# Finished states kept in a landing buffer of their own and added to the inputs one unit later, the transposed state kept in the candidate's tile, and the first two units reordered

### Which function is being tuned?

```python
h = x                                    # x: (16, 512, 256), adj: (512, 512)
for _ in range(3):
    a_in = jnp.einsum('nm,bmd->bnd', in_mat, h)
    a_out = jnp.einsum('nm,bmd->bnd', out_mat, h)
    av = jnp.concatenate([a_in, a_out], axis=-1)
    z = jax.nn.sigmoid(_lin(av, w3_w, w3_b) + _lin(h, u3_w, u3_b))
    r = jax.nn.sigmoid(_lin(av, w4_w, w4_b) + _lin(h, u3_w, u3_b))
    hv = jnp.tanh(_lin(av, w5_w, w5_b) + _lin(r * h, u5_w, u5_b))
    h = (1.0 - z) * h + z * hv
x = _layernorm(x + h, axis=-1)
```

### What does the change do?

The finished states, which land in units 0 and 5, go in a new buffer `hn_ended`; all others land in `hn` as before. `residual` for them is issued in the next unit, behind that unit's last `square_rest`, and SyncE loads into `hn_ended` only when the addition before has read it. `h_blocks` is no longer a buffer: it is a view of `v`, the candidate's tile, and ScalarE waits for the store of the blocks before it writes `v`. In the first two units the head copies of w5 and u5, the adjacency sums, the split of the odd graph's transposed input and the transpose of the first new state change places. Kept short here: semaphore comments, blank lines and the unchanged parts of the functions.

```diff
--- before.py
+++ after.py
@@ -116,12 +116,14 @@
         ht = sb("ht", [P, 2, K, N])
-        h_blocks = sb("h_blocks", [P, Q, K * C * E])
         hn = sb("hn", [P, Q, QF])
+        hn_ended = sb("hn_ended", [P, Q, QF])
         r = sb("r", [P, K, N])
...
         v = sb("v", [P, K, N])
+        h_blocks = v[:, :, :].rearrange("p k n -> p (k n)").rearrange("p (j f) -> p j f", j=Q)
         stats = sb("stats", [P, 2, C, 6])
@@ -240,6 +242,8 @@
             return x_all[:, bass.ds(2 * pair + parity, 1), :].rearrange("p b f -> p (b f)")
+        quarter = [[adj_raw[:, CH * m:CH * (m + 1), half_cols(n)] for m in range(HALVES)] for n in range(HALVES)]
         moved_rows = hn[:, :, :].rearrange("p q f -> p (q f)")
@@ -279,14 +283,17 @@
                 load_xt(pair + 1, parity)
-            def send(u):
+            def send(u, landing, residuals):
                 sp.wait_ge(blocks_ready, u)
...
                 sp.wait_ge(blocks_stored, 16 * u)
+                if residuals is not None:
+                    sp.wait_ge(y_ready, residuals)
                 for j in range(Q):
-                    sp.dma_start(hn[E * j:E * (j + 1), :, :], bounce_blocks[j]).then_inc(hn_sent, 16)
+                    sp.dma_start(landing[E * j:E * (j + 1), :, :], bounce_blocks[j]).then_inc(hn_sent, 16)
             def send_last(u):
@@ -296,8 +303,15 @@
                 final = last_pair and k_unit == UNITS - 1
-                if not (first_pair and k_unit == 0):
-                    (send_last if final else send)(UNITS * i + k_unit)
+                if final:
+                    send_last(UNITS * i + k_unit)
+                elif k_unit == 0:
+                    if not first_pair:
+                        send(UNITS * i + k_unit, hn_ended, 2 * i - 1)
+                elif k_unit == UNITS - 1:
+                    send(UNITS * i + k_unit, hn_ended, None if first_pair else 2 * i)
+                else:
+                    send(UNITS * i + k_unit, hn, None)
                 if k_unit in (1, 2) and not last_pair:
@@ -612,6 +626,9 @@
             def candidate(u):
+                if not (isinstance(u, int) and u == 1):
+                    act.wait_ge(blocks_stored, 16 * (u - 1))
                 for o in range(K):
@@ -651,7 +668,7 @@
             def sums_head(part):
-                act.wait_ge(adj_summed, 4)
+                act.wait_ge(adj_summed, 2 * part + 2)
                 nc.scalar.copy(adj_head[:, S1 + 2 * part:S1 + 2 * part + 2, :, :],
@@ -701,14 +718,18 @@
                 if isinstance(u, int) and u < PLAIN:
+                    if not very_first:
+                        sums_head(0)
                     aggregation_head(u, 0)
...
                     if very_first:
-                        for w in ("w3", "w4", "w5"):
-                            weight_head(w)
+                        weight_head("w3")
+                        weight_head("w4")
+                    else:
+                        sums_head(1)
                 else:
@@ -727,11 +748,15 @@
                     gate(u, o)
+                if very_first:
+                    weight_head("w5")
                 for o in range(K):
...
                                          ).then_inc(r_ready, 1)
+                    if o == 0 and very_first:
+                        weight_head("u5")
                     if o == 0 and not very_first and not final:
@@ -741,11 +766,7 @@
                 if very_first:
-                    weight_head("u5")
                     split_x_t(pair, other)
-                    for part in range(2):
-                        sums_head(part)
                 elif not final:
@@ -866,18 +887,20 @@
                      ).then_inc(hn_rest_ready, 1)
-            def adjacency_sums():
-                quarter = [[adj_raw[:, CH * m:CH * (m + 1), half_cols(n)] for m in range(2)] for n in range(2)]
+            def first_adjacency_sums():
                 nc.vector.tensor_tensor(adj_sums[:, 0, :, :], quarter[1][0], quarter[1][1], ALU.add).then_inc(adj_summed, 1)
-                nc.vector.tensor_tensor(adj_sums[:, 2, :, :], quarter[0][0], quarter[1][0], ALU.subtract
-                                        ).then_inc(adj_summed, 1)
                 dve.wait_ge(adj_summed, 1)
...
                                         ).then_inc(adj_summed, 1)
-                dve.wait_ge(adj_summed, 3)
+            def second_adjacency_sums():
+                nc.vector.tensor_tensor(adj_sums[:, 2, :, :], quarter[0][0], quarter[1][0], ALU.subtract
+                                        ).then_inc(adj_summed, 1)
+                dve.wait_ge(adj_summed, 2)
                 nc.vector.tensor_tensor(adj_sums[:, 3, :, :], quarter[0][1], adj_sums[:, 1, :, :], ALU.subtract
@@ -947,9 +970,11 @@
                 plus_state(u, 1, h, parity)
-            def transpose_blocks(u, parity):
+            def transpose_blocks(u, parity, ended_before=False):
+                if ended_before:
+                    hn_moved(u - 1)
                 dve.wait_ge(h_ready, 2 * u)
@@ -959,12 +984,13 @@
                 return y.rearrange("p (f c e) -> p f c e", c=C, e=E)[:, :, c, :]
-            def residual(u, pair, parity):
+            def residual(u, pair, parity, landing):
                 y = rows(pair, parity)
                 hn_moved(u)
-                nc.vector.tensor_tensor(y, hn[:, :, :].rearrange("p q f -> p (q f)"), y, ALU.add).then_inc(y_ready, 1)
+                nc.vector.tensor_tensor(y, landing[:, :, :].rearrange("p q f -> p (q f)"), y, ALU.add
+                                        ).then_inc(y_ready, 1)
             def statistics(pair, parity, chunks=range(C)):
@@ -1006,7 +1032,7 @@
                 last.then_inc(hn_moved_last, 1)
-                residual(u, PAIRS - 1, 0)
+                residual(u, PAIRS - 1, 0, hn)
                 dve.wait_ge(y_ready, B - 1)
@@ -1085,17 +1111,19 @@
                     new_state(u, h_before, other, source if split_last else None)
-                if isinstance(u, int) and u < PLAIN:
+                if very_first:
                     aggregation_rest(u, 0)
-                    if very_first:
-                        weight_sum("w3")
+                    weight_sum("w3")
                     aggregation_rest(u, 1)
-                    if very_first:
-                        weight_rest("w3")
-                    else:
-                        transpose_blocks(u, other)
+                    weight_rest("w3")
+                elif isinstance(u, int) and u < PLAIN:
+                    split_x_t(0, 1)
+                    transpose_blocks(u, other)
+                    aggregation_rest(u, 0)
+                    aggregation_rest(u, 1)
+                    second_adjacency_sums()
                 else:
-                    transpose_blocks(u, other)
+                    transpose_blocks(u, other, ended_before=k_unit < 2)
                     square_sum(u, 1, 1, pair_sum, 5, 2)
@@ -1104,11 +1132,14 @@
                 measured = k_unit in (1, 3) and not first_pair
-                if measured:
-                    dve.wait_ge(y_ready, 2 * i - 1 + k_unit // 2)
+                if k_unit < 2 and not first_pair:
+                    residual(u - 1, i - 1, k_unit, hn_ended)
                 if not ended:
                     for k in range(K):
+                        if measured and k == K - 1:
+                            dve.wait_ge(y_ready, 2 * i - 1 + k_unit // 2)
                         state_rest(u, other, k)
@@ -1119,18 +1150,17 @@
                     weight_difference()
+                    weight_sum("w5")
                     weight_rest("w4")
-                    weight_sum("w5")
+                    first_adjacency_sums()
                     weight_rest("w5")
-                    adjacency_sums()
-                    for k in range(K):
-                        reset_state(u, k, h)
+                    reset_state(u, 0, h)
+                    weight_rest("u5")
+                    reset_state(u, 1, h)
                     for k in range(K):
                         reset_rest(u, k)
-                    weight_rest("u5")
                     x_head(pair, other)
                     x_rest(pair, other)
-                    split_x_t(pair, other)
                     return
@@ -1160,8 +1190,6 @@
                 sums_of_nodes_rest(u, slice(T3, T4 + 1), slice(2, 4), 3)
-                if ended:
-                    residual(u, i if k_unit else i - 1, other)
             nc.vector.memset(zero[:, :], 0.0).then_inc(zero_ready, 1)
```

### What did one profiled run look like?

One profiled execution on the slowest core, in us unless ns is written; L12 is line 12 of the kernel. 1 busy time (PEld: TensorE's weight loads), 2 busy tenths in 40 slices (PEclk: granted clock), 3 DMA queues, 4 the chain that ended last, 5 costly groups with the idle time before them and its releaser, 6 DMA issues.

```text
span 941.3 us, 15054 instructions
## 1 busy us (share of the span) xinstructions
PE 914.9 (97%) x4901; PEld 783.8 (83%) x4901; DVE 791.5 (84%) x1553; ACT 524.9 (56%) x993; POOL 36.1 (4%) x45
## 2 busy tenths in 40 slices
PE   8999999999999999999999999999999999999996
PEld 6788888888888888888888888888887888888885
DVE  6788878887798878988888888888888888888988
ACT  4565555555555555555655565555655565556553
POOL 0000000000000000000000000000000000000014
PEclk9999999999999999999999999999999999999999
DMA  5221212222122221232213311133111421221211
GB/s 223 90 91 45 77 58 91 90 90 80 55 89 89 104 75 45 89 111 89 67 45 101 128 60 67 45 119 126 45 67 67 132 90 45 88 68 46 68 47 72
DMA packets 43882, 77.04 MB, mean 82 GB/s; under 512 B 4816, under 2 KB 28496, under 8 KB 43856
## 3 DMA queue, kind: packets, MB, share of 16 engines
q1 hardware_dynamic: 43856, 76.70, 24.3%
HBM read 44.05 MB, written 32.51 MB: 81 GB/s over the span
## 4 chain that ended last, share of the span: by engine, by line
PE 68%; DVE 19%; issue 5%; DMA 3%; ACT 3%; DVEq 1%; SPq 1%; POOL 0%; ACTq 0%
PE ps_r L473 10%; PE ps_r L391 8%; PE ps_r L389 8%; PE ps_r L390 8%; PE ps_v L389 6%; PE ps_v L391 5%; PE ps_v L390 5%; PE ps_agg L428 5%; PE ps_agg L434 5%; PE ps_agg L430 5%; DVE hn_rest L784 3%; DVE v L926 3%; DVE ht L937 2%; DVE x_all L967 2%; DVE rh L997 2%
## 5 line engine op out<-in xcount | busy, mean ns | idle before, releaser
L428 PE MATMUL ps_agg<-adj_head,hn_head 128*128 128x256 f32 x552 | 149.3, 293 | 9.9 <-DVE r L794 9.9
L389 PE MATMUL ps_r<-a_head,w_head 128*128 128x512 f32 x384 | 149.6, 390 | 1.6 <-DVE w_rest L784 1.6
L391 PE MATMUL ps_r<-a_head,w_rest 128*128 128x512 f32 x384 | 149.4, 389 | 0.0
L390 PE MATMUL ps_r<-a_rest,w_head 128*128 128x512 f32 x384 | 149.4, 389 | 0.0
L430 PE MATMUL ps_agg<-adj_rest,hn_head 128*128 128x256 f32 x552 | 143.2, 281 | 0.0
L688 ACT ACTIVATE z<-ps_r,bias 128x512 f32<-128x512 f32 x96 | 66.1, 690 | 119.0 <-PE ps_r L391 119.0
L428 PEld LDWEIGHTS ps_agg<-adj_head,hn_head 128*128 128x128 f32 x552 | 103.9, 188 | 27.2 <-issue 14.2
L434 PE MATMUL ps_agg<-adj_head,hn_rest 128*128 128x256 f32 x552 | 110.8, 282 | 0.0
L430 PEld LDWEIGHTS ps_agg<-adj_rest,hn_head 128*128 128x128 f32 x552 | 104.7, 190 | 3.4
L630 ACT COPY rh<-ps_agg 128x256 f32<-128x256 f32 x138 | 51.5, 373 | 67.5 <-PE ps_agg L434 66.2
L733 ACT ACTIVATE r<-ps_r,bias 128x512 f32<-128x512 f32 x96 | 66.2, 690 | 40.7 <-PE ps_r L391 40.6
(11 more groups left out here) (130 smaller groups left out, 1935.9 us busy)
## 6 DMA issues: line engine op xcount, KB each, us to landing
bounce<-h_blocks SPq DMA_DIRECT2D x46, 512.0 KB, 2.6
hn<-bounce SPq DMA_DIRECT2D x184, 128.0 KB, 3.0
x_all<-in_x SPq DMA_DIRECT2D x16, 512.0 KB, 3.9
xt<-in_x_t SPq DMA_DIRECT2D x16, 512.0 KB, 4.7
out<-x_all SPq DMA_DIRECT2D x15, 512.0 KB, 3.4
x_all<-in_w_t SPq DMA_DIRECT2D x3, 512.0 KB, 8.3
x_all<-in_adj_t SPq DMA_DIRECT2D x4, 256.0 KB, 5.3
x_all<-in_u_t SPq DMA_DIRECT2D x2, 256.0 KB, 7.9
```

Of the source, the lines that this page charges most:

```text
L389: nc.tensor.matmul(acc, lhs_head, rhs_head, start=first, stop=False, skip_group_check=joins)
L390: nc.tensor.matmul(acc, lhs_head, rhs_rest, start=False, stop=False, skip_group_check=joins)
L391: return nc.tensor.matmul(acc, lhs_rest, rhs_head, start=False, stop=last, skip_group_check=joins)
L428: nc.tensor.matmul(acc, hn_head[:, h, c, :], adj_head[:, a, c, :], start=c == 0 and not joins, stop=False, skip_group_check=joins)
```

### How fast was the old version?

| | before |
|---|---|
| time, median of 3 | 946.14 us |
| profiled execution: its own time | 943.21 us |
| profiled execution: its span | 941.3 us |
| TensorE (PE) busy | 914.9 us, 97% of the span |
| its weight loads (PEld) busy | 783.8 us, 83% |
| VectorE (DVE) busy | 791.5 us, 84% |
| ScalarE (ACT) busy | 524.9 us, 56% |
| GpSimd (POOL) busy | 36.1 us, 4% |
| granted TensorE clock, share of full speed | 0.998 |
| stretch 0 to 29.70 us: PE busy | 24.39 us |
| stretch 29.70 to 49.50 us: PE busy | 17.91 us |
| stretch 837.00 to 856.00 us: PE / DVE busy | 18.45 / 16.71 us |
| stretch 856.00 to 875.00 us: PE / DVE busy | 19.00 / 16.62 us |

### What was predicted before the run?

The prediction took TensorE, busy 97% of the span, as the bound; 9.9 + 1.6 + 0.8 + 1.6 = 13.9 us saved gave 932.2 us. It predicted 932.4 us, range 930.5 to 936.5 us.

### What happened to the run time?

Run time went down by 2.2%.

The kernel after takes 925.00 us (median of 4 runs, 924.72 to 925.26), against 946.09 us for the kernel before in the same session (4 runs, 944.53 to 946.62). The ratio is 0.978, with a 95% interval of 0.9763 to 0.9797: 21.1 us faster. The profiled execution after took 924.72 us.

What follows compares the result with a forecast made beforehand.

Steps and rivals of the forecast that it cites:

- the new order of the first two units: At the start: w5 head copy behind the gates 1.6 us, u5 head 0.8 us, earlier transpose in unit 1 1.6 us.
- TensorE's 14 waits: Units 0 and 1 of the seven later pairs: waits for VectorE's `square_sum` ahead of S4, all 9.9 us taken as removed.
- VectorE's idle time later in the unit: Behind the rests of the squares: VectorE idles 1.82 us for the landing of `hn`, which hides the addition's 1.13 us.
- the 1.13 us by which the addition held up the new state: Last pair: the residual addition starts when the node rests end and delays the new state by 1.13 us.
- 1.59, 0.82 and 1.89 us: TensorE's start waits: w5 head copy, u5 head issue, `rh_head`; counted as gains of 1.6, 0.8 and 1.6 us.
- the sharing of the candidate's tile with the transposed state: Shared tile: claimed free, as the store lands many microseconds before the candidate is written.
- Its way to a slower kernel: Waits ahead of tanh or transpose cost 0.35 us in each of 47 units, 16.5 us, ending at 948.7 us; slower: 0.03.

### Why was the prediction too small a gain?

The main cause of the measured outcome: the residual addition stood at the end of the unit, in a chain of VectorE work that TensorE was waiting on, and the change moved it to a place where VectorE idles. With the change complete but that addition put back at the end of the unit the kernel took 942.5 us against 925.0 us. Of these 17.5 us, 15.8 us are the addition's: in the traces, 14 spacings between the stores of successive units take 15.81 us more in all with the addition put back, 1.13 us for each addition, which is just its step on VectorE. Another 1.1 us come from first products of TensorE at half pace, which the unchanged kernel shows in one of three traces too. From before to after the same 14 spacings gave 14.8 us, and the new order of the first two units 4.6 us.

- The prediction said that the finished states' additions, two per later pair, cause TensorE's 14 waits, and that they can hide in VectorE's idle time later in the unit: right. Those 14 spacings went from 19.84 to 18.78 us on average, and the idle time in unit 1 of the last pair from 1.82 to 0.64 us.
- It took the gain of this to be the 9.9 us that TensorE's 14 waits add up to in the profile: this is the term that failed. It measured 14.8 us from before to after. The profile counts each wait from the drawn end of the last matmul, 0.17 us after the moment when the next one would have started; the first product after a stall takes another 0.10 us; and in one unit of each pair a second stall of 0.27 us (0.16 us late start, 0.11 us slower step) never appears among the matmuls' waits. In the last pair that makes 1.07 us and 1.09 us where the profile has waits of 0.80 and 0.55 us. The prediction had the better number in hand, the 1.13 us by which the addition held up the new state: 14 times that is 15.8 us. That it counts in full, because the chain has no slack, was shown only by the runs. With half the addition put back, a VectorE step of 0.60 us, each of the 14 spacings grew by 0.60 us.
- It gave 4.0 us to the new order of the first two units: the places were right, the sum a little small. With that order alone the kernel took 940.8 us against 946.2 us, 5.4 us less; both medians can hold chance parts (half pace at the start in the one traced execution with the new order alone, a fall of the clock in some of the unchanged kernel). In the traces of before and after, the third unit's store comes 4.6 us earlier although the first product started 0.27 us later, so 4.9 us. The prediction again counted the matmuls' waits (1.59, 0.82 and 1.89 us), where the weight loads stood idle 1.98, 1.21 and 2.29 us.
- It took the sharing of the candidate's tile with the transposed state to be free: right. Alone it gave 945.7 us against 946.2 us, ratio 0.9996 (0.9981 to 1.0011).
- Its way to a slower kernel was 0.35 us more in the VectorE chain of each of 47 units, from the new waits ahead of the tanh or the transpose. No run shows 0.35 us; the effect is real, but small. In units 0 and 1 of the later pairs the transpose, with one more wait ahead of it, starts 0.80 us after the instruction before it, where it was 0.72 us; the wait ahead of the tanh, alone with the shared tile, cost nothing. The kernel with everything changed but the addition back at the end has 1.0 us more in the 14 spacings than the one with the new start alone (278.73 against 277.71 us). It acts in 14 units and not in 47.
- The range, 930.5 to 936.5 us, left out two things. It allowed only 1.7 us of gain beyond the sum of the waits, and it subtracted a gain read in one trace from a median of other executions. The traced execution of before took 943.2 us and the timed ones 946.1 us. The spans differ by 18.4 us and the medians by 21.1 us. The traced execution was short in the last spacing between stores, 18.68 us where the seven other traces have 19.1 to 19.5 us. Two more traces of before show what such executions can add: a fall of TensorE's granted clock to 0.50 behind its 1.9 us wait for `rh_head` in the second unit (1.5 us), first products at half pace (1.2 us at the first store), a late landing (1.25 us). These two ran on another chip. How much of the remaining 2.7 us is that fall, which the change may prevent by taking the wait away, stays open: it showed in two of the four traces of kernels that had this wait and in none of the four that had not.

### What carries over to other kernels?

When an instruction sits in the chain that the busiest engine waits on, the gain from moving it can be its whole step on its own engine, here 1.13 us an addition, as long as the chain has no slack. The waits of TensorE's matmuls gave less than the loss here, 9.9 of 14.8 us. Check such a sum with the spacing of something that happens once per unit, and with the idle time of the weight loads. Before a gain is subtracted from a median, compare the traced execution's own time with the timed ones: where they differ by as much as a term of the sum, one trace is not the typical execution.

### What did the runs show of the hardware?

- A wait of TensorE of 1.9 us, ending at 48.1 to 49.3 us, can be followed by a granted clock of 0.50 (1.2 GHz) for about 3.4 us from about 49.4 us on: in two of four traces, at a cost of about 1.5 us in the following two spacings. In the stretch from 46 to 48 us TensorE was busy for 0.34 and 0.47 of 2 us in the two traces with the fall. In the first trace of before, with the same wait at nearly the same time and 0.19 us busy in that stretch, the clock stayed at 1.00. What decides it is not shown.
- The first products can run at half pace (0.43 us instead of 0.23 us per product of 512 columns) while the record says a granted clock of 1.00. It happened in three of the eight traces: in one of three of the unchanged kernel, in that with the new order of the first units alone and in that with the addition put back. The first store came 1.0 to 1.2 us later there than with the same order of the start at full pace.
- With one more wait ahead of it, though satisfied long before, a VectorE transpose starts 0.07 to 0.08 us later: 0.79 or 0.80 us after the instruction before it in all 14 units of each of the three kernels that have this wait, 0.72 or 0.73 us in the same units of the five other traces.
- Two adjacent VectorE instructions overlap in the trace: the addition is drawn 1.22 us long, but costs 1.13 us.
